# Attention over 32 graphs as a straight program, and expert layers routed in four parts

### Which function is being tuned?

```python
# expert layers: "glu" (16 experts, top 2), "top1" (8 experts, top 1, capacity), "top2" (8 experts, top 2)
y = layernorm(x)
logits = y @ gate_w + gate_b
chosen, weight = top_k(logits)             # weights normalised over the chosen
x = x + sum_k weight_k * expert[chosen_k](y)     # two matmuls with SiLU gate or ReLU between

# attention step (L3_gnn), per graph
y = layernorm(x)
Wh = y @ W
e = leaky_relu(Wh @ a1 + (Wh @ a2).T, 0.2)       # 256 x 256
e = where(adj > 0, e, -9e15)
p = softmax(e, axis=-1)
x = x + gelu(layernorm(p @ Wh) * gamma + beta)
```

### What does the change do?

The input is loaded in eight pieces, VectorE takes the statistics of each piece as it comes (they were taken in a stage of their own), and the zeroing of the sorted table, now 24576 rows instead of 23040, is issued in the loop of the first graph step, one sixteenth per turn. The expert layers have four parts of 12, 20, 20 and 12 tiles; the routing steps of the parts are interleaved anew. The attention step is one stage without hardware loops: the graphs run one by one, each engine's turn n works on different graphs (scores of n, transposes of the exponentials of n-1, product of n-2, statistics of n-3, affine step of n-13). The mask is added to the scores in the pass that reads them from PSUM, the leaky ReLU comes behind it and both passes are VectorE's; ScalarE no longer sums the exponentials or divides by the sum: a column of ones in Wh gives the sum, and the layer norm of the undivided rows uses its square to scale its epsilon. ScalarE normalises the input rows instead of VectorE. Affine step, GELU and addition work in place on the rows, and GpSimd makes 12 of the 16 groups of additions. The statistics of the layer norm that follows are taken here.

```diff
--- before.py
+++ after.py
@@ load_inputs @@
+    PIECES = 8
+    EACH = TILES // PIECES
     with Stage(nc, "load") as st:
-        loaded = st.sem("x_loaded")
+        loaded = [st.sem(f"x_loaded{k}") for k in range(PIECES)]
         zeroed = st.sem("identity_zeroed")
         with st.block() as block:
             @block.sync
             def _(sp):
-                sp.dma_start(core.x[:], x.rearrange("b (h p) d -> p (b h) d", p=P)).then_inc(loaded, 16)
-                sp.wait_ge(loaded, 16)
+                for k in range(PIECES):
+                    some = x[k * EACH // HALVES:(k + 1) * EACH // HALVES, :, :]
+                    sp.dma_start(core.x[:, k * EACH:(k + 1) * EACH, :], some.rearrange("b (h p) d -> p (b h) d", p=P)).then_inc(loaded[k], 16)
+
+            @block.vector
+            def _(dve):
+                nc.vector.memset(core.zeros[:], 0.0)
+                for k in range(PIECES):
+                    dve.wait_ge(loaded[k], 16)
+                    for t in range(k * EACH, (k + 1) * EACH):
+                        nc.vector.bn_stats(core.parts[:, t, :], core.x[:, t, :])
 
...
@@ power_graph_block @@
+        rows = core.sorted_in.rearrange("n d -> (n d)").rearrange("(a p f) -> a p f", a=CLEARED, p=P)
...
+                    sp.dma_start(rows[i, :, :], core.zeros[:]).then_inc(cleared, 16)
+                sp.wait_ge(cleared, 16 * CLEARED)
...
@@ expert_block @@
-PARTS = (24, 24, 16)
+PARTS = (12, 20, 20, 12)
...
                 route(0, None)
                 pe.wait_ge(upto_ready, 1)
-                route(1, 3)
+                route(1, 1)
                 route(2, 2)
-                count(2)
+                route(3, 2)
+                count(3)
                 pe.wait_ge(weights, 16 * weight_loads)
-                pe.wait_ge(table_ready, 3)
+                pe.wait_ge(table_ready, len(PARTS))
...
+                def keep(a, b):
+                    for n in range(a, b):
+                        keep_y_t(n)
+
+                first, second, third = FIRST_GROUP[1:]
                 root_of(0, 0, STARTS[1])
-                for n in range(4):
-                    keep_y_t(n)
+                keep(0, first - 1)
                 root_of(1, STARTS[1], STARTS[2])
-                for n in range(4, FIRST_GROUP[2]):
-                    keep_y_t(n)
+                keep(first - 1, first + 1)
                 exp_of(0)
-                root_of(2, STARTS[2], TILES)
-                for n in range(FIRST_GROUP[2], GROUPS_ROUTED):
-                    keep_y_t(n)
+                keep(first + 1, second - 1)
+                root_of(2, STARTS[2], STARTS[3])
+                keep(second - 1, second + 2)
                 exp_of(1)
+                keep(second + 2, third - 1)
+                root_of(3, STARTS[3], TILES)
+                keep(third - 1, third + 2)
                 exp_of(2)
+                keep(third + 2, GROUPS_ROUTED)
+                exp_of(3)
...
                 normalise(2)
                 choose(1)
                 assign(1)
+                moments(3)
+                normalise(3)
                 choose(2)
                 assign(2)
+                choose(3)
+                assign(3)
...
@@ attention_block, the old body removed @@
+    BATCH = 8
+    GROUP = 4
+    POOLED = 12
+    GROUPS = TILES // GROUP
+    with Stage(nc, "attend") as st:
+        attended = st.sb("attended", [P, TILES, D + 1])
...
+        y = [st.sb(f"y{s}", [P, HALVES, D]) for s in range(3)]
+        y_t = [st.sb(f"y_t{s}", [P, N]) for s in range(2)]
+        wh = [st.sb(f"one_wh_s1{s}", [P, HALVES, D + 2]) for s in range(3)]
+        e = [st.sb(f"e{s}", [P, HALVES, N]) for s in range(2)]
+        low = [st.sb(f"minus_max{s}", [P, HALVES]) for s in range(2)]
...
+        def tiles_of(batch):
+            return slice(batch * BATCH * HALVES, (batch + 1) * BATCH * HALVES)
+
+        with st.block() as block:
+            @block.sync
+            def _(sp):
...
+                for n in range(B):
+                    if n >= 3:
+                        sp.wait_ge(masked_ready, n - 2)
+                    sp.dma_start(adj_sb[n % 3][:], adj[n, :, :].rearrange("(h p) n -> p h n", p=P)).then_inc(adj_loaded[n % 3], 16)
+                    if n == 2:
+                        sp.dma_start(scale[:], row(gamma)).then_inc(affine_loaded, 16)
+                        sp.dma_start(shift[:], row(beta)).then_inc(affine_loaded, 16)
+
+            @block.gpsimd
+            def _(pool):
+                for n in range(B):
+                    pool.wait_ge(adj_loaded[n % 3], 16 * (n // 3) + 16)
+                    if n >= 3:
+                        pool.wait_ge(s_taken, n - 2)
+                    nc.gpsimd.tensor_scalar(masked[n % 3][:], adj_sb[n % 3][:], 0.0, MASKED, ALU.is_le, ALU.mult).then_inc(masked_ready, 1)
+                for g in range(POOLED):
+                    pool.wait_ge(gelu_ready, g + 1)
+                    here = core.x[:, g * GROUP:(g + 1) * GROUP, :]
+                    nc.gpsimd.tensor_tensor(here, here, attended[:, g * GROUP:(g + 1) * GROUP, 1:], ALU.add).then_inc(x_pooled, 1)
+
+            @block.tensor
+            def _(pe):
+                mm = nc.tensor.matmul
+
+                def scores(n):
+                    pe.wait_ge(y_t_ready, n + 1)
+                    if n >= 2:
+                        pe.wait_ge(wh_ready, n - 1)
+                    for h in range(HALVES):
+                        last = mm(ps_w[n % 2][:, h * (D + 1):(h + 1) * (D + 1)], y_t[n % 2][:, h * P:(h + 1) * P], w_sb[:, 0:D + 1], start=True, stop=True)
+                    last.then_inc(wh_ps, 1)
+                    if n >= 2:
+                        pe.wait_ge(s_taken, n - 1)
+                    mm(ps_s[n % 2][:, 0:N], wa2[:], y_t[n % 2][:], start=True, stop=True).then_inc(s_ps, 1)
+
+                def turn_y(n):
+                    pe.wait_ge(y_ready, n + 1)
+                    if n >= 1:
+                        pe.wait_ge(y_t_ready, n)
+                    for h in range(HALVES):
+                        last = nc.tensor.transpose(ps_y[:, h * P:(h + 1) * P], y[n % 3][:, h, :], core.ident[:])
+                    last.then_inc(y_ps, 1)
+
+                def turn_p(n):
+                    pe.wait_ge(p_ready, n + 1)
+                    if n >= 2:
+                        pe.wait_ge(p_t_ready, n - 1)
+                    for j in range(HALVES):
+                        for h in range(HALVES):
+                            last = nc.tensor.transpose(ps_p[n % 2][:, j * N + h * P:j * N + (h + 1) * P], e[n % 2][:, h, j * P:(j + 1) * P], core.ident[:])
+                    last.then_inc(p_ps, 1)
+
+                def product(n):
+                    pe.wait_ge(p_t_ready, n + 1)
+                    pe.wait_ge(wh_ready, n + 1)
+                    if n >= 1:
+                        pe.wait_ge(out_kept, n)
+                    for h in range(HALVES):
+                        for j in range(HALVES):
+                            last = mm(ps_o[:, h * (D + 1):(h + 1) * (D + 1)], p_t[n % 2][:, j, h * P:(h + 1) * P], wh[n % 3][:, j, 0:D + 1],
+                                      start=j == 0, stop=j == HALVES - 1)
+                    last.then_inc(out_ps, 1)
+
+                pe.wait_ge(weights, 48)
+                mm(ps_o[:, 0:2], w_t_sb[:], a_sb[:], start=True, stop=True).then_inc(wa_ps, 1)
+                turn_y(0)
+                pe.wait_ge(wa_ready, 1)
+                for n in range(B + 2):
+                    if n < B:
+                        scores(n)
+                    if n + 1 < B:
+                        turn_y(n + 1)
+                    if 0 <= n - 1 < B:
+                        turn_p(n - 1)
+                    if n >= 2:
+                        product(n - 2)
+
+            @block.scalar
+            def _(act):
+                a_ = nc.scalar.activation
+
+                def normalise(n):
+                    if n >= 3:
+                        act.wait_ge(y_ps, n - 2)
+                    for h in range(HALVES):
+                        t = n * HALVES + h
+                        last = a_(y[n % 3][:, h, :], core.x[:, t, :], ACT.Identity, bias=minus[:, t:t + 1], scale=core.rstd[:, t:t + 1])
+                    last.then_inc(y_ready, 1)
+
+                def keep_y_t(n):
+                    act.wait_ge(y_ps, n + 1)
+                    if n >= 2:
+                        act.wait_ge(s_ps, n - 1)
+                    nc.scalar.copy(y_t[n % 2][:], ps_y[:, 0:N]).then_inc(y_t_ready, 1)
+
+                def exponentials(n):
+                    act.wait_ge(e_ready, n + 1)
+                    for h in range(HALVES):
+                        last = a_(e[n % 2][:, h, :], e[n % 2][:, h, :], ACT.Exp, bias=low[n % 2][:, h:h + 1])
+                    last.then_inc(p_ready, 1)
+
+                def keep_out(n):
+                    act.wait_ge(out_ps, n + 1)
+                    nc.scalar.copy(attended[:, n * HALVES:(n + 1) * HALVES, :].rearrange("p h d -> p (h d)"),
```

(202 more changed lines are left out.)

216 lines of the change are left out of this document (removed).

### What did one profiled run look like?

One profiled execution on the slowest core, in us unless ns is written; L12 is line 12 of the kernel. 1 busy time (PEld: TensorE's weight loads), 2 busy tenths in 40 slices (PEclk: granted clock), 3 DMA queues, 4 the chain that ended last, 5 costly groups with the idle time before them and its releaser, 6 DMA issues. The chain is left out here.

```text
span 3442.7 us, 61108 instructions
## 1 busy us (share of the span) xinstructions
PE 2529.3 (73%) x17102; PEld 2163.2 (63%) x17102; DVE 1999.7 (58%) x7175; ACT 1382.2 (40%) x4097; POOL 886.2 (26%) x884
## 2 busy tenths in 40 slices
PE   1873999356579489999998589944530898958777
PEld 1763989345579477777776489944430674437777
DVE  3676355343635878888887624444458793336623
ACT  0531777211169352222222156635641563223433
POOL 0115764400063400000000476362212231022100
PEclk9985999667579799999999599976765899968899
DMA  5130444200424222333331233321100121000034
GB/s 199 55 105 37 135 127 110 78 14 0 107 90 125 71 96 90 113 109 132 127 115 55 66 114 113 95 79 45 37 18 11 68 97 59 0 15 0 0 120 128
DMA packets 243762, 271.71 MB, mean 79 GB/s; under 512 B 41284, under 2 KB 193860, under 8 KB 243524
## 3 DMA queue, kind: packets, MB, share of 16 engines
q1 hardware_dynamic: 221764, 222.66, 20.5%
q0 software_dynamic: 21760, 46.18, 4.4%
HBM read 183.81 MB, written 81.27 MB: 77 GB/s over the span
## 5 line engine op out<-in xcount | busy, mean ns | idle before, releaser
L654 ACT ACTIVATE top_hidden<-top_ps_up,top_b_up 128x128 f32<-128x128 f32 x960 | 274.8, 369 | 102.8 <-PE top_ps_up L583 97.1
L1522 PE MATMUL _scan_ps_reset_candidate<-x,ident 128*128 128x256 f32 (+1 forms) x822 | 260.8, 402 | 1.8 <-PEq L84 1.8
L583 PE MATMUL top_ps_up<-top_rows_t,top_w_up_here 128*128 128x128 f32 x1920 | 259.1, 279 | 0.8 <-ACT top_rows_t L637 0.7
L591 PE MATMUL top_ps_out<-top_w_down,top_hidden 128*128 x1920 | 253.5, 275 | 1.9 <-DVE top_out L823 1.8
L532 POOL DMA_INDIRECT top_rows_back<-sorted_out,top_slot x192 | 189.1, 985 | 207.7 <-DMA sorted_out<-top_out 125.7
L583 PEld LDWEIGHTS top_ps_up<-top_rows_t,top_w_up_here 128*128 128x128 f32 x1920 | 237.9, 195 | 2.2 <-ACT top_rows_t L637 1.6
L591 PEld LDWEIGHTS top_ps_out<-top_w_down,top_hidden 128*128 128x128 f32 x1920 | 233.6, 192 | 2.6 <-issue 2.6
L510 POOL IOTA top_expert_number_int<- 128x8 int32 x2 | 0.3, 138 | 903.2 <-POOLq L84 903.2
L823 DVE TENSOR_TENSOR top_out<-top_ps_out,top_b_down 128x128 f32<-128x128 f32 x240 | 69.6, 290 | 228.2 <-PE top_ps_out L591 226.1
L583 PE MATMUL glu_ps_up<-glu_rows_t,glu_w_up_here 128*128 128x128 f32 x1408 | 190.8, 279 | 7.3 <-DVE glu_hidden L813 4.6
L583 PEld LDWEIGHTS glu_ps_up<-glu_rows_t,glu_w_up_here 128*128 128x128 f32 x1408 | 173.3, 194 | 10.4 <-ACT glu_rows_t L637 8.6
(11 more groups left out here) (487 smaller groups left out, 6771.3 us busy)
## 6 DMA issues: line engine op xcount, KB each, us to landing
recur_adj_adj<-adj_band_scaled SPq DMA_DIRECT2D x32, 896.0 KB, 4.6
slice_weights<-make_sw SPq DMA_DIRECT2D x32, 512.0 KB, 2.6
spread_sw<-slice_weights SPq DMA_DIRECT2D x32, 512.0 KB, 3.6
recur_scan_push_adj<-in_push_adj SPq DMA_DIRECT2D x62, 256.0 KB
top_rows<-sorted_in SPq DMA_DIRECT2D x120, 128.0 KB
sorted_out<-top_out SPq DMA_DIRECT2D x120, 128.0 KB
recur_adj_adj<-in_far_adj SPq DMA_DIRECT2D x28, 512.0 KB, 4.3
sorted_in<-table_zeros SPq DMA_DIRECT2D x20, 576.0 KB
```

The source lines that it names most:

```text
L583: last = nc.tensor.matmul(ps_u[n % 2][:, c * P:(c + 1) * P], w_here[n % 2][:, c * P:(c + 1) * P], g_t[n % 2][:], start=True, stop=True)
L591: last = nc.tensor.matmul(ps_o[n % 2][:, 0:D], hid[n % 3][:, c * P:(c + 1) * P], wd[:, bass.ds(expert[n] * (HC * D) + c * D, D)], start=c ...
L654: last = nc.scalar.activation(hid[n % 3][:, c * P:(c + 1) * P], ps_u[n % 2][:, c * P:(c + 1) * P], ACT.Relu, bias=bu[:, bass.ds(expert[n] ...
L1522: return nc.tensor.matmul(out, lhs, rhs, start=start, stop=stop, skip_group_check=True)
```

### How fast was the old version?

| | before |
|---|---|
| time, median of 3 runs | 3441.68 us (3440.5 to 3443.09) |
| profiled execution: its own time, span | 3444.31 us, 3442.7 us |
| PE, PEld busy | 2529.3 us (73%), 2163.2 us (63%) |
| DVE, ACT, POOL busy | 1999.7 us (58%), 1382.2 us (40%), 886.2 us (26%) |
| attention loop (2332 to 2560 us) | 228 us |
| layer norm, GELU, addition, layer norm (2560 to 2662 us) | 102 us |

### What was expected?

The prediction took attention as bound by the round trip within a pair of graphs, with ScalarE to set the pace afterwards. Start, power loop, attention and expert layers summed as 3441.7 - 39 + 5 - 105 + 8 = 3311 us, range 3272 to 3350.

### Faster or slower?

New time over old: 0.9876, so faster.

The kernel takes 3397.73 us (3397.47 to 3402.49, four runs) against 3441.54 us before on the same chip: ratio 0.9876, 95% interval 0.986 to 0.9892. It is 44 us faster, where 131 us were forecast, and the time lies outside the range.

The account below looks back on a forecast made before the run.

Parts of the forecast that it names:

- The start, 39 us less: Start of the kernel: statistics per landed piece and moved zeroing bring the power stage's first tile from 71.25 to 32 us.
- 5 us lost in the loop of the first graph step: Power loop (first graph step): it shares its transfers with the zeroing writes, which costs 5 us.
- net 8 us slower: Expert layers: 32 more row tiles cost 52 us, of which about 25 and 19 us come back.
- the 32 further row tiles: Expert layers: a fourth part adds 16, 8 and 8 row tiles at 1.64 us each, 52 us in all.
- the smaller last part: Expert layers: four tiles less to gather in the last part give back 25 us over three layers.
- an earlier first scatter: Expert layers: the first scatter comes earlier and gives back about 19 us.
- Attention, 105 us less: Attention with layer norm, GELU, addition and statistics: 330 us become about 225 us with several graphs under way.
- ScalarE should set the pace, 5 us a graph: Attention loop: with several graphs under way ScalarE bounds it, 5 us a graph against 7.1 before.
- the 165 us of the sum: Attention loop: about 165 us for 33 turns.
- The other terms: Attention: 5 us to start, 15 us for Sqrt turns and last affine steps, 40 us for GELU, addition and statistics.
- The strongest way to the other side: Attention turns stay 7 us, fourth part costs full 52 us, zeros delay adjacency loads: about 3480 us; chance of slower 0.02.

### Why was the prediction wrong?

The main cause of the measured outcome: the new attention stage is worth 71 to 75 us (with the old one put back alone the kernel took 3472.41 us instead of 3397.73) and the new start 42 us less 4 us by the marks of the traces, but the four parts of the expert layers take 64 to 67 us back (with three parts of 24, 24 and 16 tiles again, alone, it took 3333.73 us). Nearly all of that is a wait of VectorE for rows that GpSimd had not yet gathered: with the four parts kept and only VectorE's additions of the first part's rows made later, in the gated and the last layer, the kernel took 3336.91 us. And attention gained less than it could, since VectorE and ScalarE waited for each other once per graph: with VectorE's statistics taken one turn later, alone, the kernel took 3339.8 us. No run has both edits; if their gains of 60.8 and 57.9 us added up, the kernel would take about 3279 us, by my estimate.

The forecast was 3311 us, 87 us too little. Two of its terms missed, the expert layers by 59 us and attention by 34 us.

- The start, 39 us less, and 5 us lost in the loop of the first graph step: right. Measured -41.7 and +3.9 us between the marks; no run puts the start back alone. The zeroing writes now share SyncE's queue with the adjacency loads of that loop, and TensorE's weight loads wait 22.2 us for these loads, where they waited 14.3 us before. That this is the whole of the 3.9 us is not shown.

- Expert layers, "net 8 us slower": this step failed. Measured +30.6, +13.9 and +22.6 us, 67.1 in all. The sum held the 32 further row tiles (52 us), the smaller last part (25 us back) and an earlier first scatter (19 us back). With the additions of the first part put off these terms hold in their sums over the three layers: +55.1 us between the first and the last row tile, -31.5 us behind the last, -18.1 us ahead of the first, +5.5 us in all. They do not hold layer by layer: in the kernel after the top-1 layer lost 13.9 us, since its first row tile came 5.7 us later and not earlier, and its row tiles took 15.9 us more against 7.7 us less behind them (its waits for gathered rows are only 11.2 us, 7.2 us before). What the sum left out, and so put at nothing, was a wait that the smaller first part makes. GpSimd makes both the scatters and the gathers, in order, one scatter every 1.27 us; the 128 scatters of the gated layer run for 164 us in the kernel before (279.4 to 443.4 us) and 165 us in the kernel after (230.4 to 395.7 us). Before, the first part had 64 row tiles, and GpSimd waited for its last store until 451.3 us, behind the last scatter; VectorE's first addition came in time (idle 0.18 us before it). Now the first part has 40 row tiles, the loop starts earlier (303 instead of 346 us), and VectorE comes to the first addition at 375.9 us, 20 us before the last scatter. It executes in order, so the additions hold up the hidden rows behind them, and with these TensorE: VectorE waits 24.90 us in the gated layer and 37.65 us in the last one. The Trainium skill, page "Perfetto Trace Analysis", section "Sequencer Loop", describes an engine instruction as waiting in the engine's queue for its semaphore; the trace agrees, since nothing of VectorE lies between 375.9 and 400.8 us, although TensorE had products ready for it.

- Attention, 105 us less: right in direction, 34 us too much. The failed step is "ScalarE should set the pace, 5 us a graph"; 6.3 us were measured, 31 us more over the loop than the 165 us of the sum, with ScalarE busy for 3.3 us of them (106.34 us over 32 graphs). The other terms held: 9 us to start (5 in the sum), 55 us from the last pass over the scores to the next Sqrt (55 in the sum). What set the pace was no engine but a ring through VectorE and ScalarE, with TensorE's transposes in it: in turn n VectorE first takes the statistics of graph n-3, whose rows ScalarE copies in the same turn behind the exponentials of n-1, and only then makes the scores of n, for which ScalarE waits with its next exponentials. Exponentials, transposes, their copy, the copy of the products, statistics, affine step and the three passes over the scores so run one behind the other, 6.5 to 7 us a round where the affine step is in it. VectorE waits 85.9 us in all for ScalarE's copy, and ScalarE 73.0 us for VectorE's passes. With the statistics one turn later these waits are 3.1 and 5.0 us, a graph takes 4.3 us and the kernel 3339.8 us. The stage is then 134.8 us shorter than before, more than the forecast, and even then ScalarE does not set the pace alone: VectorE is busy for 77% of the loop and ScalarE for 73%.

- The strongest way to the other side, turns of attention that stay long because each engine waits for the next in order, named the right mechanism for part of the loss; it took it as all or nothing (7 us a graph) and had little weight (0.02 for slower). It also named the moved statistics, for the length that they add to VectorE's turn; that is 0.5 us, and what cost the time was their place in the turn. That the fourth part could cost its full 52 us was named too, but for the row tiles, which is not where the loss lay.

- The Trainium skill, page "Perfetto Trace Analysis", section "Identifying Performance Opportunities", advises to find the most-contended engine and then the gaps on it and the semaphore behind each. In attention the first half would have helped little: the busiest engine, TensorE, is at 65% (135.06 of 209 us), in part because it runs at a lower clock. The second half, applied to VectorE, which is busy for 54% (113.13 us), finds the cause: 85.9 us of gaps ahead of one line, all released by one copy of ScalarE.

### What carries over to other kernels?

When work is cut into smaller parts, look at when the consumer of the first part comes by, not only at the cost of the parts: an engine whose gathers stand behind all its scatters in the code returns nothing before the last scatter, and an in-order engine that asks for it earlier stops the whole loop (24.90 and 37.65 us here). When stages are put side by side in one program, follow each engine's turn and ask of its first wait whether the other engine does that work before or behind what this turn is to deliver; if the two wait for each other within a turn, take one of them a turn later. This ring showed as two long waits of about the same size (85.9 and 73.0 us), each naming the other engine, while no engine was busy for more than 65% of the stage.

### What did the runs show of the hardware?

- TensorE's granted clock followed the ring. In the attention loop it was 0.73 of full speed (2.4 GHz) on average, between its levels 1.2 and 2.4 GHz; with the statistics a turn later it was 0.89, and the same 640 matmuls took 101.45 us instead of 135.06 us. The mean of a transpose of exponentials fell from 339 to 295 ns. In one round of the kernel after TensorE waited 2.46 us for exponentials, until 2458.57 us, and its clock fell from 0.92 in that stretch to 0.50 in the next, which is 1.2 GHz; in a stretch of the run with later statistics, where only waits of 1.04 us are left, it was 1.00, which is 2.4 GHz. The kernel after in the first two lines, the statistics a turn later in the third:

```profile
2456.00:2459.00 3.00, 0.54 (x3) 0.43 (x3) 1.51 (x3) 1.16 (x3) 2.35 (x1) 0.92 0.00 0
2459.00:2463.00 4.00, 2.96 (x14) 2.58 (x13) 2.35 (x8) 1.89 (x5) 0.00 (x0) 0.50 0.24 68
2438.00:2446.00 8.00, 5.92 (x45) 5.09 (x43) 7.62 (x25) 6.14 (x16) 4.71 (x2) 1.00 0.23 67
```

  So a wait on VectorE made TensorE's own work look a third larger. The Trainium skill, page "TensorE: Matmul & The Clock Gate", section "What's actually happening", says that an idle array falls to 1.2 GHz and that activity releases it; both runs agree in direction, 0.73 with the longer waits and 0.89 without them.
- An indirect transfer kept GpSimd busy for 0.97 us (scatter) or 0.95 us (gather), medians, with 0.30 us between two, in all six kernels that were traced. Their order in the code decided when rows came back: the first gather of the gated layer started at 396.94 us, right behind the last scatter, and had not waited for its rows.
- With zeroing writes of 768 KB per turn beside two adjacency loads of 256 KB, the loop of the first graph step took 3.9 us more over its 16 turns, while the core moved 123 GB/s there, against 57 GB/s before (last figure of each line; the kernel before first):

```profile
71.00:240.00 169.00, 130.67 (x960) 114.84 (x960) 112.34 (x418) 80.24 (x288) 23.33 (x36) 0.97 0.19 57
29.00:202.00 173.00, 135.87 (x960) 116.21 (x960) 109.60 (x404) 80.05 (x288) 23.36 (x36) 0.99 0.36 123
```
